# A window-attention, MLP and global-attention kernel: the image loop written out in each engine's program

### Which function is being tuned?

```python
def layer0(x):
    h = relu(group_norm(x + window_cosine_attention(x)))
    m = group_norm(h)
    m = w2 @ relu(w1 @ m + b1) + b2
    return relu(group_norm(h + m))

def layer1(z):                       # 4 heads of 16 channels, n = 3136 positions
    q, k, v = split(w_qkv @ z)
    p = softmax(einsum("bhdn,bhdm->bhnm", q, k) * 16 ** -0.5)
    return w_proj @ einsum("bhnm,bhdm->bhdn", p, v) + z

out = layer1(layer0(x))              # x: [16, 64, 56, 56]
```

### What does the change do?

Each engine's loop over the first 15 images, a loop on the chip, becomes a loop of the program that writes the kernel: every image is written out, and `b` is a number everywhere. The conditions that told a register from a number now tell image 0 from the others. The helper `wait_apart` loses the register and the extra wait that it made for each register value.

```diff
         def image_in(b):
-            return b - 1 if isinstance(b, int) else (b + IMAGES - 1) % IMAGES
+            return (b + IMAGES - 1) % IMAGES
...
         def wait_apart(eng, semaphore, value):
-            if not isinstance(value, int):
-                value = eng.to_reg(value)
-                eng.wait_ge(s_zeroed, ZEROED)
             eng.wait_ge(semaphore, value)
...
                     if i == 0:
-                        if not isinstance(t, int):
+                        if t > 0:
                             sp.wait_ge(s_gv, t * 3)
                             wait_apart(sp, s_z_stored, t * 16)
...
-                    image = 0 if isinstance(t, int) else t
+                    image = t
...
-                    wait_apart(sp, s_z_stored, (b + (0 if isinstance(b, int) and b == IMAGES else 1)) * 16)
+                    wait_apart(sp, s_z_stored, min(b + 1, IMAGES) * 16)
...
-            with sp.Fori(0, IMAGES - 1) as b:
+            for b in range(IMAGES - 1):
                 for it in MORE["SP"]:
                     step(it, b)
...
-            with pe.Fori(0, IMAGES - 1) as b:
+            for b in range(IMAGES - 1):
                 before = lead_in_emptied(b)
                 for it in MORE["PE"]:
                     step(it, b, before)
```

More of the change, by code:

```diff
@@ L852, in _ @@
                 step(it, -1)
-            with pl.Fori(0, IMAGES - 1) as b:
+            for b in range(IMAGES - 1):
                 for it in MORE["POOL"]:
@@ L933, in _ @@
                 step(it, -1)
-            with act.Fori(0, IMAGES - 1) as b:
+            for b in range(IMAGES - 1):
                 for it in MORE["ACT"]:
@@ L998, in step @@
                     dve.wait_ge(s_shift_rows, shift_count(it, b))
-                    if it.i > 0 or not isinstance(t, int):
+                    if it.i > 0 or t > 0:
                         dve.wait_ge(s_shift_loaded, (shift_count(it, b) - 1) * 48)
@@ L1003, in step @@
                 elif it.kind == "qk":
-                    if it.i == 0 and not isinstance(t, int):
+                    if it.i == 0 and t > 0:
                         for h in range(H1):
@@ L1156, in _ @@
             assert chain[0] == CHAIN, chain
-            chain[0] = 0
-            with dve.Fori(0, IMAGES - 1) as b:
+            for b in range(IMAGES - 1):
+                chain[0] = 0
                 for it in MORE["DVE"]:
                     step(it, b)
-            assert chain[0] == CHAIN, chain
+                assert chain[0] == CHAIN, chain
             for it in LAST["DVE"]:
```

### What did one profiled run look like?

One profiled execution on the slowest core, in us unless ns is written; L12 is line 12 of the kernel. 1 busy time (PEld: TensorE's weight loads), 2 busy tenths in 40 slices (PEclk: granted clock), 3 DMA queues, 4 the chain that ended last, 5 costly groups with the idle time before them and its releaser, 6 DMA issues.

```text
span 9726.9 us, 373040 instructions
## 1 busy us (share of the span) xinstructions
PE 8771.4 (90%) x145926; PEld 4275.9 (44%) x145926; DVE 7528.1 (77%) x9622; ACT 6459.0 (66%) x13874; POOL 834.0 (9%) x676
## 2 busy tenths in 40 slices
PE   4799999999999999999999999999999999999997
PEld 2344444444444444444444444444444444444443
DVE  3677887777787787887778877777877878877785
ACT  1466676676766667666666766767666676666777
POOL 3000100101000000000001001010000000000000
PEclk8799999999999999999999999999999999999999
DMA  1201102020020201102011020100202011020110
GB/s 29 42 10 23 30 6 45 10 37 16 9 42 8 43 11 22 29 7 44 10 22 31 6 44 10 33 20 9 42 8 43 11 21 31 7 44 10 22 23 18
DMA packets 123195, 225.77 MB, mean 23 GB/s; under 512 B 57218, under 2 KB 89090, under 8 KB 121354
## 3 DMA queue, kind: packets, MB, share of 16 engines
q1 hardware_dynamic: 121490, 201.52, 11.5%
HBM read 67.50 MB, written 42.73 MB: 11 GB/s over the span
## 4 chain that ended last, share of the span: by engine, by line
PE 71%; DVE 12%; DMA 5%; SPq 5%; issue 4%; ACT 3%; DVEq 0%; POOL 0%; ACTq 0%; POOLq 0%
PE PS L1210 20%; PE PS L1351 20%; PE PS L1363 19%; DVE small L991 7%; PE PS L1251 3%; PE PS L1271 2%; SPq L696 2%; DMA q_stack<-neg_rows 2%; DVE small L1030 1%; ACT exps L929 1%; SPq L725 1%; PE PS L1303 1%; DVE win_scores L1033 1%; PE PS L1312 1%; DMA tok_unit<-in_query_ident 1%
## 5 line engine op out<-in xcount | busy, mean ns | idle before, releaser
L929 ACT ACTIVATE exps<-PS 128x392 f32<-128x392 f32 x12800 | 5656.2, 499 | 2602.4 <-PE PS L1351 2089.2
L991 DVE TENSOR_REDUCE small<-PS 128x1 f32<-128x784 f32 x6400 | 5912.9, 966 | 964.4 <-PE PS L1210 775.6
L1351 PE MATMUL PS<-q_stack,k_stack 99*32 99x392 bf16 x51200 | 3802.0, 338 | 181.7 <-DMA q_stack<-neg_rows 85.0
L1210 PE MATMUL PS<-k_stack,q_stack 96*32 96x392 bf16 x51200 | 3497.5, 353 | 300.8 <-DVE small L991 194.9
L1363 PE MATMUL PS<-exps,v_all 128*32 128x392 f32 x25600 | 2740.7, 500 | 34.9 <-DVE o_st L1151 27.5
L1351 PEld LDWEIGHTS PS<-q_stack,k_stack 99*32 99x32 bf16 x51200 | 1461.7, 97 | 1845.9 <-ACT exps L929 1030.4
L1210 PEld LDWEIGHTS PS<-k_stack,q_stack 96*32 96x32 bf16 x51200 | 1210.7, 99 | 2020.5 <-DVE small L991 1148.6
L1363 PEld LDWEIGHTS PS<-exps,v_all 128*32 128x32 f32 x25600 | 802.3, 111 | 331.4 <-issue 62.0
L829 POOL TENSOR_TENSOR win_scores<-win_scores,small 128x784 f32<-128x784 f32 x256 | 384.5, 1502 | 3917.4 <-DVE small L1042 3917.4
L1030 DVE TENSOR_REDUCE small<-PS 128x16 f32<-128x784 f32 x256 | 247.2, 966 | 369.2 <-PE PS L1251 369.2
L1251 PE MATMUL PS<-kmask,tok_unit 113*64 113x392 f32 (+1 forms) x2048 | 399.5, 513 | 77.3 <-DMA tok_unit<-in_query_ident 69.6
(11 more groups left out here) (113 smaller groups left out, 3030.9 us busy)
## 6 DMA issues: line engine op xcount, KB each, us to landing
q_stack<-tok_qk SPq DMA_DIRECT2D x320, 98.0 KB, 3.7
k_stack<-tok_qk SPq DMA_DIRECT2D x320, 98.0 KB, 4.2
kmask<-tok_unit SPq DMA_DIRECT2D x1024, 12.2 KB
att<-scratch_att SPq DMA_DIRECT2D x68, 196.0 KB
z_half<-scratch_z SPq DMA_DIRECT2D x34, 392.0 KB, 5.8
inv_sums<-scratch_rden SPq DMA_DIRECT2D x272, 49.0 KB, 2.1
out<-inv_sums SPq DMA_DIRECT2D x68, 196.0 KB, 2.7
scratch_att<-o_st SPq DMA_DIRECT2D x512, 26.0 KB
```

The lines of the kernel that those rows point to most:

```text
L929: nc.scalar.activation(exps(u), PS[:, u % SCORE_BANKS, 0:GTOK], ACT.Exp, scale=D1 ** -0.5).then_inc(s_exps, 1)
L991: nc.vector.tensor_reduce(max_parts[:, n_:n_ + 1], slot(), op=ALU.max, axis=AX.XY)\
L1210: last = mm(PS[32 * r:32 * r + 32, it.bank + j, 0:GTOK], q_stack[0:STACK, stage // 2, q0:q0 + 32], k_stack[0:STACK, stage // 2, chunk * GT ...
L1351: last = mm(PS[32 * r:32 * r + 32, u % SCORE_BANKS, 0:GTOK], k_stack[0:STACK + SHIFT, h, k0:k0 + 32], q_stack[0:STACK + SHIFT, h, c * GTOK ...
```

### How long did it take before?

| | before |
|---|---|
| time, median of 3 runs | 9722.46 us (9721.43 to 9723.59) |
| the profiled execution: its own time, its span | 9728.87 us, 9726.9 us |
| instructions | 373,040 |
| busy: TensorE, VectorE, ScalarE, GpSimd | 90%, 77%, 66%, 9% |
| granted TensorE clock, mean | 0.935 |
| chain that ended last | TensorE 71%, VectorE 12%, DMA 5%, SyncE's queue 5%, "issue" 4%, ScalarE 3% |
| instruction queue (q8) | 1255 packets, 20.56 MB, 0.9% of 16 DMA engines |

### What happened to the run time?

Change in run time: -0.7%.

| | before | after |
|---|---|---|
| time, median | 9723.59 us (9721.43 to 9737.89, 5 runs) | 9658.44 us (9643.00 to 9675.36, 5 runs) |
| ratio to before | | 0.993 (95% interval 0.9914 to 0.9947) |
| the profiled execution: its own time, its span | 9728.87 us, 9726.9 us | 9645.41 us, 9643.6 us |
| mean distance from one image's first TensorE instruction to the next one's (15 distances of the trace) | 591.96 us | 586.67 us |

A forecast was written before the change was run, and what follows sets the result against it. The prediction took TensorE to bound the kernel, busy for 90% of the span. From 9722 us it took 42 for the gaps, gave back 4 and took 3 for registers and waits: 9681 us, range 9658 to 9698.

The forecast's parts named there:

- The gap at each branch: TensorE, passing between images in the loop, idles 3.0 to 3.2 us under "issue" at each of fourteen jumps back.
- the gap counts in full: At the jumps back on TensorE: no other engine covers the idle, so writing out saves 14 x 3.0 = 42 us.
- 4 us given back: First scores after each jump meet the shift rows' landing and slow clock longer: 0.3 us a jump, 4 us lost.
- registers are nearly free: Registers and extra waits in the loop cost almost nothing: 3 us allowed in all, on SyncE's chain between transfers.
- Fetching: Instruction queue: should not grow from 20.56 MB, about 55 bytes per instruction, as the loop's body is fetched anew every pass.
- The rival: Fetching sixteen straight-code images stalls TensorE some 4 us more per image, about 9745 us; slower by over 0.2%: chance 0.03.

### Why the prediction had the side right and the cause wrong

**The main cause.** What the change gains comes from the register instructions that it takes out on every engine, those that compute the values of waits and the addresses of transfers, with the extra waits, and not from the branches. In the written-out form, putting the registers back on all engines took the kernel from 9658 to 9760 us; taking the branch gap out of the looped kernel, with the registers left, gave 9727 against 9731 us, a ratio of 0.9997 (0.9988 to 1.0006). The change itself measured 9658 against 9724 us, 0.993 (0.9914 to 0.9947), where 9681 had been forecast.

**The gap at each branch was there, and went.** The prediction found TensorE idle for about 3 us at each of 14 jumps back. That held: 43.8 us of such idle before in 18 pieces, 42.4 us of it in the 14 jumps, and none after. The Trainium skill, in "Runtime: NRT & Kernel Launch", section "Instruction fetch mechanics", says that a taken branch to code outside the window held on chip stalls the engine for a fetch. The trace agrees with 2.74 to 3.31 us on TensorE in this kernel. With the loop in place, an instruction that announces the branch at the top of the pass took TensorE's gap down to 0.04 us. The Trainium skill, in the same section, calls prefetching purely sequential; the measurement differs and decides.

**The step that failed: that the gap counts in full.** The prediction reasoned that no other engine covers the gap, since ScalarE has no work at that moment and VectorE waits for TensorE, and counted 42 us with 4 us given back. Two covers were missed. VectorE branches at the same moment and had about 2 us of its own, which shows only when TensorE's is gone. And SyncE's queue is at that time finishing the previous image, at a pace set by a store of its own. With all branches announced, VectorE waits some 38 us after the passage for transfers of this queue, and TensorE for VectorE: 27.4 us in 14 waits that the kernel before does not have. About 60 us after the passage the next stage's first scores wait for transfers at the end of the same queue. So TensorE is 3 us ahead after the passage, 1.5 us after the first of these waits, about 0.8 us at those scores and 0.2 us at the image's end. The prediction looked at the engine shown idle in the microseconds around the gap; it left out what the next things on which TensorE waits had depended on.

**The step that failed on the other side: that registers are nearly free.** The prediction allowed 3 us for them, since the last image with constants ran the same instructions at about the same mean length. Measured, putting them back on all engines of the written-out kernel cost about 100 us. Two things were wrong with the reason. A mean length cannot show work between instructions: with registers on TensorE alone the score, maximum and weighing matmuls kept means of 338, 353 and 500 ns, yet by the ratios the kernel took 47 us longer, and TensorE shows some 37 us of pauses at places 256 instructions apart, where the next packet of instructions comes in. And the comparison looked at compute engines in a steady stretch and not at SyncE, where a pause between two transfers is 0.48 us with registers and 0.10 us with constants, and where registers alone cost 28 us. The time covered, divided by the count, had hinted at it before: 219.2 us for 2940 score matmuls in the loop, 74.6 ns each, against 73.9 ns in the last image, though the two differ in what runs beside them.

**Fetching** held for the change: the instruction queue moved 18.79 MB after and 20.56 MB before. The prediction divided the 20.56 MB by the instructions of all engines, 55 bytes each; the queue's packets go with TensorE's alone, one for 256 of them. That the body was fetched anew on every pass stands: 1,255 packets before, where TensorE's 316,619 instructions fill 1,237. The rival, that straight code would stall TensorE by some 4 us more per image, did not come about for the change, which leaves 1.2 us of "issue" in TensorE's list of waits. With registers on TensorE, 8% more instructions, straight code does show such pauses: some 37 us at the step of 256, about 2.5 us for each of 15 images. Written out with registers on all engines the kernel is 33 us slower by the medians than the loop with all branches announced, though neither has a gap and both compute the same registers; TensorE shows about 15 us of "issue" in the first, 26 of the 29 pauses at that step, and 5 us in the second. How much of the 33 us these pauses make stays open. What a branch would cost in a kernel without register waits stays open too, since a loop cannot have constants there.

**The total** came within 23 us of the measured one by luck: a gain that was counted and did not come stood in for one that came and was not counted.

### What carries over to other kernels?

A gap on the busiest engine is worth what is left of it at the next place where that engine waits for something that did not depend on it; follow that something back, here SyncE's queue, before the gap is multiplied by its count. To see what work between instructions costs, look at an engine's busy and idle time as a whole, at the time from one instruction's start to the next one's, and at the pauses in the queue that issues the transfers; the mean length of an instruction shows none of it. In this kernel, with a known number of passes and many waits in a pass, constants in the waits were worth more than the branches that went with them.

### What did the runs show of the hardware?

- A pause between two transfers in SyncE's queue, with waits that are long reached, is 0.48 us where the values of the waits and the address of the transfer are computed in registers, 0.10 us where they are constants.
- A register instruction takes 37 ns (median) in TensorE's and ScalarE's record, 46 ns in SyncE's and 53 ns in VectorE's. 24,180 of them on TensorE cost 47 us of the kernel's time, so about 2 ns each come through (47 us / 24,180); of SyncE's 1,455 about 19 ns each (28 us / 1,455).
- In the straight code with these 24,180, TensorE's instructions show some 37 us of pauses at a step of 256 (74.5 us at that place of the count against a median of 36.9 us), the step at which the instruction queue brings a packet; 30 of the 36 instructions there that start over 0.6 us after the one before start 1.2 to 1.7 us after a packet has landed. With constants on TensorE no place stands out like that (at most 46.0 us).
- A branch back stops TensorE for 2.74 to 3.31 us in the kernel before, and VectorE for 1.99 to 2.30 us once TensorE's branch is announced, over 14 passages each; announced at the top of the pass on all engines, it leaves TensorE 0.03 to 0.04 us, and VectorE no pause over 0.66 us in the 6 us behind it, in the same 14 passages.
- The instruction queue moves 1,255 packets, 20.56 MB, in the kernel before, for 316,619 instructions of TensorE, and 1,236 packets, 20.25 MB, in the written-out one with the same registers, for 316,603: the loops saved no fetching.
